# The spare PSUM bank of a state-space stage: its products are taken out one state later

## The chip, the cores and the metric

The kernel runs on one core of a Trainium2 chip. The time is device time in microseconds (us) of one launch, and the number compared is the median of several runs. Five engines with a program each work side by side and meet at semaphores: PE (TensorE, the matrix engine), DVE (VectorE), ACT (ScalarE), POOL (GpSimd) and SP (SyncE), which here only issues DMAs.

## What is computed

Two layers, each with a mixer and a block of experts, on 4096 tokens of width 256. Only the second layer's mixer, a selective state-space scan, is touched. Cut to what matters (`xs`, `z` and the weights come from the stage before):

```python
dt = softplus(xs @ dt_w.T + dt_b)          # 4096 x 512
Bp, Cp = xs @ B_proj_w.T, xs @ C_proj_w.T  # 4096 x 16 each
A = -exp(A_log)                            # 512 x 16
def step(h, inp):                          # over the 4096 tokens
    a = exp(dt_t[..., None] * A)
    b = dt_t[..., None] * B_t[:, None, :] * x_t[..., None]
    h = a * h + b
    y_t = einsum('bdn,bn->bd', h, C_t)
y = (ys + D_param * xs) * silu(z)
x = x + y @ out_proj_w.T
```

## The kernel before

The 4096 tokens are cut into 8 chunks (`NCH`) of 512 (`CH`), and the 512 channels lie on 128 partitions times 4 groups (`KI`). The stage, `mamba`, walks over 8 chunks times 16 states (`NS`), 128 steps numbered `g`, with `c, n = divmod(g, NS)`. "State n" below is the step of state n of a chunk. In each step:

- SP loads the row of B of that state, spread over all partitions (`load_b`, L1718), into one of two buffers. Before it may overwrite one, the gain of two states before must be made.
- POOL makes the gain, dt times x times B (`make_gain`, L1924), for all four groups. It waits for the row of B and for the scans of two states before (its buffers are two).
- ACT makes four decays (`decays`, L1854), one per group, into two PSUM banks by turns, so each waits for the scan of two groups before. After the last scan it copies the last column (`keep_last`, L1859).
- DVE scans the four groups (`scan`, L1970), and multiplies the result with the row of C (`times_c`, L1978).
- PE spreads the next row of C into a bank (`spread_c`, L1774), once the product of this state is done, and adds the product into `ps_y` with an identity matrix (`add`, L1782).

One PSUM bank, `misc`, is spare. In it PE makes the products that the neighbouring chunks need, one job at a time, in the order of a table (`PE_AT`): in state 1 B and C of the next chunk ("bc", L1758), in states 3, 5, 7, 9 the four rate products of the next chunk ("rate", L1747), in 11 and 13 the two halves of the output of the chunk before ("out", L1764). PE begins job n between the addition of state n-1 and the next row of C. A job waits (`misc_free`) until the one before has been taken out.

Who takes them out, all by `job_at(c, n - k)`, k being how many states behind PE's: ACT copies bc (`copy_bc`, L1813) and takes the rates through softplus (`softplus`, L1827 and L1831, k = 0; the exponential and the logarithm, `softplus_log`, L1840 and L1842, k = 1); they stand behind the second decay of the next state and ahead of its third and fourth. DVE adds the output (`add_out`, L1992, k = 0) behind `times_c`. POOL splits C into three bf16 parts (`split_c`, L1894 to L1904, k = 2) and ends the rates (`rates`, L1911 and L1915, k = 3). SP stores B from the copied bank (`store_b`, L1710) in state 4, ahead of that state's row of B.

When a chunk is over, DVE adds the skip term (`finish`, L1985) in state 0 of the next, and POOL multiplies with z (`gate`, L1932) in states 2 to 5, one group in each. SP loads z for them: groups 2 and 3 of the last chunk behind the rows of B of states 3 and 4, and groups 0 and 1 of this chunk behind that of state 5. A z load waits until the gate that last read its buffer is done.

Of the kernel before, what the change touches and what calls it, by code (L numbers as in the profile page):

```python
# [29 lines left out]
NCH = T // CH  # L30
# [1578 lines left out]
def mamba(nc, w, xs_t, z_dram, x_t):  # L1609
# [10 lines left out]
    with Stage(nc, "mb") as s:  # L1620
# [80 lines left out]
        with s.block() as block:  # L1701
            @block.sync
            def _(sp):
                for dst, name in ((ident[:], "ident"), (sel_f32, "sel_c"), (a_log[:], "a_log"), (skip[:], "skip"),
                                  (w_dt[:], "w_dt"), (w_bc[:], "w_bc"), (bias[:], "dt_b"), (w_out[:], "w_out")):
                    sp.dma_start(dst, w[name]).then_inc(w_loaded, 16)

                def store_b(c):
                    sp.wait_ge(bc_copied, c + 1)
                    sp.dma_start(b_dram[:, cols(c)], bc[0:NS, :]).then_inc(b_stored, 16)  # L1710

                def load_b(g):
                    c, n = divmod(g, NS)
                    if n == 0:
                        sp.wait_ge(b_stored, 16 * (c + 1))
                    if g >= RING:
                        sp.wait_ge(gain_ready, g - RING + 1)
                    sp.dma_start(b_row[:, g % RING, :], b_dram[n:n + 1, cols(c)].to_broadcast([P, CH])  # L1718
                                 ).then_inc(b_loaded[g % RING], 16)

                def load_z(c, m):
                    i = c * KI + m
                    if i >= 2:
                        sp.wait_ge(gated, i - 1)
                    sp.dma_start(z[:, m % 2, :], z_dram[m, :, cols(c)]).then_inc(z_loaded[m % 2], 16)

                store_b(0)
                for c in range(NCH):
                    for n in range(NS):
                        if n == 4 and c + 1 < NCH:  # L1730
                            store_b(c + 1)
                        load_b(c * NS + n)
                        if n == 5:
                            load_z(c, 0)
                            load_z(c, 1)
                        if n in (3, 4) and c >= 1:
                            load_z(c - 1, n - 1)
                load_z(NCH - 1, 2)
                load_z(NCH - 1, 3)
# [63 lines left out]
            def _(act):  # L1803
# [64 lines left out]
                for g in range(STATES):  # L1868
                    c, n = divmod(g, NS)
                    decays(g, range(2, KI))  # L1870
                    if g + 1 < STATES:
                        decays(g + 1, range(0, 1))
                    keep_last(g)
                    if g + 1 < STATES:
                        decays(g + 1, range(1, 2))
                    job = job_at(c, n - 1)
                    if job and job[0] == "rate":
                        softplus_log(job[1], job[2])
                    job = job_at(c, n)
                    if job and job[0] == "bc":  # L1880
                        copy_bc(job[1])
                    elif job and job[0] == "rate":
                        softplus(job[1], job[2])

            @block.gpsimd
            def _(pool):
# [50 lines left out]
                for g in range(STATES):  # L1937
                    c, n = divmod(g, NS)
                    make_gain(g)
                    job = job_at(c, n - 2)  # L1940
                    if job and job[0] == "bc":
                        split_c(job[1])
                    job = job_at(c, n - 3)
                    if job and job[0] == "rate":
                        rates(job[1], job[2])
                    if n in (2, 3, 4, 5) and c >= 1:
                        gate(c - 1, n - 2)
# [3 lines left out]
            @block.vector  # L1951
            def _(dve):
                dve.memset(last[:], 0.0).then_inc(zeroed, 1)
                dve.wait_ge(w_loaded, 16 * 8)
                dve.tensor_copy(sel[:], sel_f32).then_inc(sel_ready, 1)
                dve.wait_ge(a_exp, 1)
                dve.tensor_scalar(a_col[:], a_col[:], -1.0, None, ALU.mult).then_inc(a_ready, 1)
                dve.wait_ge(zeroed, 1)
                dve.wait_ge(sel_ready, 1)

                def scan(g):
                    c, n = divmod(g, NS)
                    dve.wait_ge(gain_ready, g + 1)
                    if g >= 1:
                        dve.wait_ge(last_ready, g)
                        dve.wait_ge(ch_ready, g)
                    for m in range(KI):
                        i = g * KI + m
                        dve.wait_ge(decay_ready, i + 1)
                        dve.tensor_tensor_scan(h[:, m, :], decay[:, i % 2, :], gain[:, g % 2, m, :],  # L1970
                                               last[:, n, m:m + 1], ALU.mult, ALU.add).then_inc(h_ready, 1)

                def times_c(g):
                    dve.wait_ge(c_spread, g + 1)
                    dve.wait_ge(h_ready, (g + 1) * KI)
                    if g >= 2:
                        dve.wait_ge(y_added, g - 1)
                    dve.tensor_tensor(ch[:, g % 2], h[:], ps_c[:].unsqueeze(1).to_broadcast([P, KI, CH]),  # L1978
                                      ALU.mult).then_inc(ch_ready, 1)

                def finish(c):
                    dve.wait_ge(y_added, (c + 1) * NS)
                    for m in range(KI):
                        x_c = xs_t[:, m, cols(c)]
                        st = dve.scalar_tensor_tensor(out=x_c, in0=x_c, scalar=skip[:, m:m + 1], in1=ps_y[:, m, :],  # L1985
                                                      op0=ALU.mult, op1=ALU.add)
                    st.then_inc(y_done, 1)

                def add_out(c, m):
                    dve.wait_ge(misc_full, job_number["out", c, m] + 1)  # L1990
                    x_c = x_t[:, m, cols(c)]
                    dve.tensor_tensor(x_c, x_c, misc[:], ALU.add).then_inc(misc_free, 1)  # L1992

                for g in range(STATES):
                    c, n = divmod(g, NS)
                    scan(g)
                    if n == 0 and c >= 1:
                        finish(c - 1)
                    times_c(g)
                    job = job_at(c, n)  # L2000
                    if job and job[0] == "out":
                        add_out(job[1], job[2])
                finish(NCH - 1)
                for m in range(KD):
                    add_out(NCH - 1, m)
# [460 lines left out]
```

## Time and profile before

| | us |
|---|---|
| median of 3 runs | 4406.68 (4405.6 to 4408.85) |
| profiled execution | 4412.75 |
| its span, first to last instruction | 4411.0 |
| state-space stage, first scan to last product | 1019.2 |

The profile is one execution. The granted clock in it is TensorE's: at 1.2 GHz one of these 128x512 f32 additions takes about twice as long as at 2.4 GHz. In the timelines each row is one instruction or a run of equal ones, with its start, how long it took, and in brackets how long the engine had stood idle before it and who released it. Where a wait is for several semaphores, the row names the one that came last by the profile.

### The profile page before, as it was taken

To read this page: it belongs to the slowest core of one execution; us is meant where nothing else is said; L and a number is where in the kernel's file an instruction comes from. 1 tells how busy PE (TensorE), PEld (TensorE's weight loads), DVE (VectorE), ACT (ScalarE), POOL (GpSimd) and SP (SyncE) were. 2 spreads that over 40 slices of the span, in tenths; PEclk is the share of its full clock that TensorE was granted. 3 is DMA by queue.
4 is the path that set the end of the run, shared out by engine and by line. 5 is a ranking of instruction groups with operands and counts; after the bars stand their busy time and mean duration, and the time that the engine had idled before them with its cause. 6 is when DMAs were issued, how large, how long until landed. Compare 5 with 4: busy or idle time off the path is not lost. (4 is left out here: it accounts for less than half of the span.)

```text
span 4411.0 us, 61379 instructions
## 1 busy us (share of the span) xinstructions
PE 3800.8 (86%) x19906; PEld 1928.2 (44%) x19906; DVE 2989.2 (68%) x3917; ACT 2359.5 (53%) x4824; POOL 2261.8 (51%) x2624
## 2 busy tenths in 40 slices
PE   8699999999999999953999999968677777776699
PEld 2333333333333333313988888833233333332266
DVE  5567788788878878823433333347498999999743
ACT  4477777777777777741443333336344444444243
POOL 2434553543322222216777777785576777776400
PEclk8899999999999999976999999979788999998899
DMA  5632232231121122114999999954111111111000
GB/s 184 187 96 74 67 89 57 70 79 47 48 73 52 40 70 57 42 36 138 340 329 327 323 327 323 294 227 167 64 36 38 43 43 43 43 42 42 24 30 24
DMA packets 239648, 511.40 MB, mean 116 GB/s; under 512 B 48525, under 2 KB 118051, under 8 KB 233100
## 3 DMA queue, kind: packets, MB, share of 16 engines
q1 hardware_dynamic: 195676, 422.92, 30.5%
q0 software_dynamic: 39056, 76.24, 5.7%
q10 hardware_dynamic: 4608, 8.39, 0.5%
q8 instruction: 161, 2.64, 0.3%
q14 instruction: 147, 1.20, 0.1%
HBM read 411.17 MB, written 104.60 MB: 117 GB/s over the span
## 5 line engine op out<-in xcount | busy, mean ns | idle before, releaser
L764 DVE TENSOR_REDUCE attn_part_max<-attn_score_q 128x2 f32<-128x1024 f32 (+1 forms) x1152 | 1298.2, 1162 | 307.0 <-PE attn_score_q L1007 204.0
L906 ACT ACTIVATE attn_prob<-attn_score 128x512 f32<-128x512 f32 (+3 forms) x2304 | 1158.6, 566 | 394.2 <-PE attn_score L1045 390.0
L1045 PE MATMUL attn_score<-attn_q_rows,attn_k_rows 99*128 99x512 bf16 (+3 forms) x2304 | 746.3, 365 | 4.1 <-ACT attn_prob L906 4.1
L1924 POOL TENSOR_TENSOR mb_gain<-mb_dtx,mb_b_row 128x2048 f32<-128x2048 f32 x128 | 579.1, 4525 | 285.6 <-DVE mb_h L1970 268.9
L1970 DVE TENSOR_TENSOR_SCAN mb_h<-mb_decay,mb_last,mb_gain 128x512 f32<-128x512 f32 x512 | 617.9, 1266 | 81.9 <-ACT mb_decay L1854 29.6
L1063 PE MATMUL attn_acc<-attn_prob,attn_v_all 128*32 128x512 f32 (+3 forms) x4608 | 623.6, 569 | 4.9 <-DVE attn_part_max L764 4.1
L1854 ACT ACTIVATE mb_decay<-mb_dt,mb_a_col 128x512 f32<-128x512 f32 x512 | 349.8, 686 | 422.4 <-DVE mb_h L1970 419.1
L1782 PE MATMUL mb_ps_y<-mb_ch,mb_ident 128*128 128x512 f32 x1024 | 555.0, 694 | 1.9 <-DVE mb_ch L1978 1.9
L1007 PE MATMUL attn_score_q<-attn_k_rows,attn_q_rows 96*128 96x512 bf16 x1792 | 534.8, 379 | 11.5 <-DVE attn_v_all L755 5.9
L1045 PEld LDWEIGHTS attn_score<-attn_q_rows,attn_k_rows 99*128 99x128 bf16 x2304 | 216.5, 97 | 648.7 <-ACT attn_prob L906 414.8
L1297 PE MATMUL exp_ps_h<-exp_x_k,exp_w_gu 128*128 128x128 f32 x3840 | 483.7, 276 | 0.0
L1297 PEld LDWEIGHTS exp_ps_h<-exp_x_k,exp_w_gu 128*128 128x128 f32 x3840 | 456.7, 193 | 0.1
L1261 DVE TENSOR_TENSOR exp_h_a<-exp_act_a,exp_ps_h 128x128 f32<-128x128 f32 x320 | 92.2, 288 | 452.3 <-ACT exp_act_b L1233 449.6
L659 POOL TENSOR_SCALAR_AFFINE_SELECT attn_prob<-attn_prob 128x128 f32<-128x128 f32 x512 | 131.2, 292 | 502.8 <-ACT attn_prob L906 502.4
L1208 POOL DMA_INDIRECT y_rows<-exp_y,exp_to_row x320 | 325.3, 1016 | 98.9 <-issue 73.1
L1202 POOL DMA_INDIRECT exp_rows<-x_rows,exp_from_row x320 | 309.4, 967 | 105.7 <-issue 85.8
L1782 PEld LDWEIGHTS mb_ps_y<-mb_ch,mb_ident 128*128 128x128 f32 x1024 | 231.6, 226 | 261.9 <-issue 254.7
L1978 DVE TENSOR_TENSOR mb_ch<-mb_h,mb_ps_c 128x2048 f32<-128x2048 f32 x128 | 292.8, 2287 | 11.4 <-issue 0.4
L1774 PE MATMUL mb_ps_c<-mb_c_part,mb_sel 96*128 96x512 bf16 x128 | 54.5, 426 | 282.4 <-DVE mb_ch L1978 280.6
L1232 ACT ACTIVATE exp_act_a<-exp_ps_h 128x128 f32<-128x128 f32 x320 | 88.7, 277 | 388.9 <-PE exp_ps_h L1297 383.0
L730 POOL DMA_INDIRECT slot_meta<-attn_meta,attn_slot x256 | 250.8, 980 | 67.6 <-issue 55.1
L1007 PEld LDWEIGHTS attn_score_q<-attn_k_rows,attn_q_rows 96*128 96x128 bf16 x1792 | 172.9, 98 | 165.0 <-DVE attn_part_max L764 12.1
(274 smaller groups left out, 4930.2 us busy)
## 6 DMA issues: line engine op xcount, KB each, us to landing
exp_w_gu<-in_gate_up SPq DMA_DIRECT2D x320, 512.0 KB
csin_got<-y_rows SPq DMA_DIRECT2D x32, 1024.0 KB
mb_b_row<-b_rows SPq DMA_DIRECT2D x128, 256.0 KB
exp_w_dn<-in_down SPq DMA_DIRECT2D x320, 64.0 KB
num_rows<-attn_acc_sb SPq DMA_DIRECT2D x128, 128.0 KB
attn_half<-num_rows SPq DMA_DIRECT2D x32, 512.0 KB, 6.1
qk_rows<-qkv_part SPq DMA_DIRECT2D x32, 384.0 KB
attn_q_rows<-qk_rows SPq DMA_DIRECT2D x128, 96.0 KB
```

The lines of the kernel that those rows point to most:

```text
L764: dve.tensor_reduce(part_max[:, p % PART_RING, 2 * a:2 * a + 2, q:q + 1], score_q[:, item % 2, :, 0:width], AX_X, ALU.max).then_inc(max_ta ...
L906: act.activation(prob[:, s % 2, r, lo:CH], score[:, item % 3, lo:CH], ACT.Exp, scale=DH ** -0.5).then_inc(score_taken, 1)
L1007: mm = pe.matmul(out, lhs, k_rows[0:ROWS, k0:k0 + CH], start=True, stop=True)
L1045: pe.matmul(score[:, item % 3, lo:CH], k_rows[0:ROWS + 3, k0:k0 + P], q_rows[0:ROWS + 3, p % Q_RING, lo:CH], start=True, stop=True).then_i ...
L1063: mm = pe.matmul(acc[32 * r:32 * r + 32, lo:CH], v_all[:, 4 * q + r, c:c + 32], prob[:, s % 2, r, lo:CH], start=(q == 0 and j > 0), stop=( ...
L1202: pool.indirect_dma_start(out=rows[:, t % RING, :], out_offset=None, in_=xn_dram, in_offset=bass.IndirectOffsetOnAxis(from_row[:, t:t + 1], 0)
L1208: pool.indirect_dma_start(out=yt_dram, out_offset=bass.IndirectOffsetOnAxis(to_row[:, t:t + 1], 0), in_=y[:, t % RING, :], in_offset=None, ...
L1297: mm = pe.matmul(ps_h[:, u, m * P:(m + 1) * P], w_gu[:, v, at:at + P], x_k[:, u, k, :], start=(k == 0), stop=(k == KD - 1))
L1782: mm = pe.matmul(ps_y[:, m, :], ident[:], ch[:, g % 2, m, :], start=(n == 0), stop=(n == NS - 1))
L1854: act.activation(decay[:, i % 2, :], dt[:, c % 2, m, :], ACT.Exp, scale=a_col[:, m, n:n + 1]).then_inc(decay_ready, 1)
L1924: pool.tensor_tensor(gain[:, g % 2], dtx[:, c % 2], b_row[:, g % RING, :].unsqueeze(1).to_broadcast([P, KI, CH]), ALU.mult).then_inc(gain_ ...
L1970: dve.tensor_tensor_scan(h[:, m, :], decay[:, i % 2, :], gain[:, g % 2, m, :], last[:, n, m:m + 1], ALU.mult, ALU.add).then_inc(h_ready, 1)
```

## The change

Every place at which another engine takes a product of PE's, or works on it further, moves by one state: k becomes 1 for the copy, the softplus and the output addition, 2 for the exponential and logarithm, 3 for the split of C and 4 for the end of the rates. The store of B moves from state 4 to state 5. PE's own program and the table `PE_AT` stay.

```diff
                     for n in range(NS):
-                        if n == 4 and c + 1 < NCH:
+                        if n == 5 and c + 1 < NCH:
                             store_b(c + 1)
...
-                    job = job_at(c, n - 1)
+                    job = job_at(c, n - 2)
                     if job and job[0] == "rate":
                         softplus_log(job[1], job[2])
-                    job = job_at(c, n)
+                    job = job_at(c, n - 1)
                     if job and job[0] == "bc":
                         copy_bc(job[1])
...
-                    job = job_at(c, n - 2)
+                    job = job_at(c, n - 3)
                     if job and job[0] == "bc":
                         split_c(job[1])
-                    job = job_at(c, n - 3)
+                    job = job_at(c, n - 4)
                     if job and job[0] == "rate":
                         rates(job[1], job[2])
...
-                    job = job_at(c, n)
+                    job = job_at(c, n - 1)
                     if job and job[0] == "out":
                         add_out(job[1], job[2])
```

On ACT, at the first job of the stage (chunk 0, state 1): four decays and the copy of the last column make a state, then the copy of B and C.

```order
 L1854 ACTIVATE mb_decay<-mb_dt,mb_a_col 128x512 x4
 L1859 ACTIVATE mb_last<-mb_h 128x4
+L1854 ACTIVATE mb_decay<-mb_dt,mb_a_col 128x512 x4
+L1859 ACTIVATE mb_last<-mb_h 128x4
 L1854 ACTIVATE mb_decay<-mb_dt,mb_a_col 128x512
 L1813 ACTIVATE mb_bc<-mb_misc 128x512
```

One more state stands ahead of the copy; all jobs behind it keep their distance to it and move along.

On DVE, at the end of chunk 1, the second output addition (L1992) and the skip addition of the next chunk (L1985):

```order
 L1978 TENSOR_TENSOR mb_ch<-mb_h,mb_ps_c 128x2048
 L1970 SCALAR_TENSOR_TENSOR mb_h<-mb_decay,mb_last,mb_gain 128x512 x4
-L1978 TENSOR_TENSOR mb_ch<-mb_h,mb_ps_c 128x2048
-L1970 SCALAR_TENSOR_TENSOR mb_h<-mb_decay,mb_last,mb_gain 128x512 x4
 L1985 SCALAR_TENSOR_TENSOR xs_t<-xs_t,mb_skip,mb_ps_y 128x512 x4
 L1978 TENSOR_TENSOR mb_ch<-mb_h,mb_ps_c 128x2048
```

One state fewer lies between the output additions and the skip addition.

On POOL, in chunk 1 from the gain of state 2 (L1924) to that of state 5, before:

```order
1738 L1932 TENSOR_TENSOR xs_t<-xs_t,mb_z 128x512
1739 L1924 TENSOR_TENSOR mb_gain<-mb_dtx,mb_b_row 128x2048
1740 L1894 CAST mb_c_part<-mb_bc 96x512
1741 L1896 TENSOR_TENSOR mb_bc_rest<-mb_bc,mb_c_part 96x512
1742 L1898 CAST mb_bc_mid<-mb_bc_rest 96x512
1743 L1900 TENSOR_TENSOR mb_bc_low<-mb_bc_rest,mb_bc_mid 96x512
1744 L1902 COPY mb_c_part<-mb_bc_mid 32x512
1745 L1904 COPY mb_c_part<-mb_bc_low 32x512
1746 L1932 TENSOR_TENSOR xs_t<-xs_t,mb_z 128x512
1747 L1924 TENSOR_TENSOR mb_gain<-mb_dtx,mb_b_row 128x2048
```

And of the change, the same place:

```order
1738 L1932 TENSOR_TENSOR xs_t<-xs_t,mb_z 128x512
1739 L1924 TENSOR_TENSOR mb_gain<-mb_dtx,mb_b_row 128x2048
1740 L1932 TENSOR_TENSOR xs_t<-xs_t,mb_z 128x512
1741 L1924 TENSOR_TENSOR mb_gain<-mb_dtx,mb_b_row 128x2048
1742 L1894 CAST mb_c_part<-mb_bc 96x512
1743 L1896 TENSOR_TENSOR mb_bc_rest<-mb_bc,mb_c_part 96x512
1744 L1898 CAST mb_bc_mid<-mb_bc_rest 96x512
1745 L1900 TENSOR_TENSOR mb_bc_low<-mb_bc_rest,mb_bc_mid 96x512
1746 L1902 COPY mb_c_part<-mb_bc_mid 32x512
1747 L1904 COPY mb_c_part<-mb_bc_low 32x512
1748 L1932 TENSOR_TENSOR xs_t<-xs_t,mb_z 128x512
```

The six instructions of the split now stand behind the gain of state 4, with two gates (L1932) ahead of them and two behind.

## Rows read from the trace of the kernel before

**Rows 1.** The profile page: the span, with the number of instructions.

```profile
span 4411.0 us, 61379 instructions
```

**Rows 2.** Stretches, the stage: us, then busy time and instructions of each engine.

```profile
3143.00:4162.20 1019.20, 744.73 (x1536) 308.77 (x1536) 936.73 (x682) 435.97 (x757) 711.27 (x253) 0.88 0.13 41
```

**Rows 3.** Timeline of DVE in the stage: start, us, engine, line, operation, tiles.

```profile
3250.30 4.81 DVE L1970 TENSOR_TENSOR_SCAN mb_h<-mb_decay,mb_last,mb_gain 128x512 f32<-128x512 f32 x4 [0.20 <-DVE mb_ch L1978]
...
3257.69 4.81 DVE L1970 TENSOR_TENSOR_SCAN mb_h<-mb_decay,mb_last,mb_gain 128x512 f32<-128x512 f32 x4 [0.20 <-DVE mb_ch L1978]
...
3292.48 2.46 DVE L1970 TENSOR_TENSOR_SCAN mb_h<-mb_decay,mb_last,mb_gain 128x512 f32<-128x512 f32 x2 [0.34 <-ACT mb_decay L1854]
...
3342.07 2.29 DVE L1978 TENSOR_TENSOR mb_ch<-mb_h,mb_ps_c 128x2048 f32<-128x2048 f32 x1
```

**Rows 4.** Waits of DVE in the stage: us in total, times, longest.

```profile
DVE mb_h L1970 <- ACT mb_decay L1854: 29.6, 24, 2.4
...
DVE x_t L1992 <- PE mb_misc L1764: 17.1, 9, 2.8
DVE xs_t L1985 <- PE mb_ps_y L1782: 0.7, 1, 0.7
```

**Rows 5.** Waits of ACT in the stage, same columns.

```profile
ACT mb_mag L1827 <- PE mb_misc L1747: 77.4, 28, 4.5
```

**Rows 6.** Timeline of all engines around one rate job.

```profile
3350.96 3.60 PE L1747 MATMUL mb_misc<-xs_t,mb_w_dt 128*128 128x512 f32 x8
...
3351.95 2.46 DVE L1970 TENSOR_TENSOR_SCAN mb_h<-mb_decay,mb_last,mb_gain 128x512 f32<-128x512 f32 x2 [0.20 <-DVE mb_ch L1978]
...
3354.39 0.38 PE L1774 MATMUL mb_ps_c<-mb_c_part,mb_sel 96*128 96x512 bf16 x1
...
3354.59 0.69 ACT L1827 ACTIVATE mb_mag<-mb_misc,mb_bias 128x512 f32<-128x512 f32 x1 [4.41 <-PE mb_misc L1747]
...
3356.70 2.46 DVE L1970 TENSOR_TENSOR_SCAN mb_h<-mb_decay,mb_last,mb_gain 128x512 f32<-128x512 f32 x2 [2.29 <-ACT mb_decay L1854]
...
3359.31 0.67 ACT L1854 ACTIVATE mb_decay<-mb_dt,mb_a_col 128x512 f32<-128x512 f32 x1
...
3361.74 4.81 DVE L1970 TENSOR_TENSOR_SCAN mb_h<-mb_decay,mb_last,mb_gain 128x512 f32<-128x512 f32 x4 [0.20 <-DVE mb_ch L1978]
```

**Rows 7.** Timeline of PE: the C row and the addition before that job.

```profile
3344.41 0.61 PE L1774 MATMUL mb_ps_c<-mb_c_part,mb_sel 96*128 96x512 bf16 x1 [3.39 <-DVE mb_ch L1978]
3344.82 6.31 PE L1782 MATMUL mb_ps_y<-mb_ch,mb_ident 128*128 128x512 f32 x8
```

**Rows 8.** Timeline of DVE: an output addition.

```profile
3371.72 0.69 DVE L1992 TENSOR_TENSOR x_t<-x_t,mb_misc 128x512 f32<-128x512 f32 x1 [2.79 <-PE mb_misc L1764]
```

**Rows 9.** Tile mb_misc: instructions, their shortest, median and longest ns.

```profile
L1747 PE MATMUL mb_misc<-xs_t,mb_w_dt x224: 592/593/593, 3173.3 to 3989.4; 128*128 128x512 f32 x112
```

**Rows 10.** Timeline of POOL in chunk 1, from the gain of state 3.

```profile
3287.24 4.53 POOL L1924 TENSOR_TENSOR mb_gain<-mb_dtx,mb_b_row 128x2048 f32<-128x2048 f32 x1 [4.08 <-DVE mb_h L1970]
3291.74 0.61 POOL L1894 CAST mb_c_part<-mb_bc 96x512 bf16<-96x512 f32 x1
...
3296.89 1.27 POOL L1932 TENSOR_TENSOR xs_t<-xs_t,mb_z 128x512 f32<-128x512 f32 x1
3298.12 4.51 POOL L1924 TENSOR_TENSOR mb_gain<-mb_dtx,mb_b_row 128x2048 f32<-128x2048 f32 x1
3302.60 1.26 POOL L1932 TENSOR_TENSOR xs_t<-xs_t,mb_z 128x512 f32<-128x512 f32 x1
...
3308.31 1.25 POOL L1932 TENSOR_TENSOR xs_t<-xs_t,mb_z 128x512 f32<-128x512 f32 x1
3313.63 4.52 POOL L1924 TENSOR_TENSOR mb_gain<-mb_dtx,mb_b_row 128x2048 f32<-128x2048 f32 x1 [4.07 <-DVE mb_h L1970]
```

**Rows 11.** Timeline of SP's queue: B rows issued from state 6 on.

```profile
3309.95 15.60 SPq L1718 DMA_DIRECT2D mb_b_row<-b_rows  x4
```

**Rows 12.** Timeline of DVE: the skip addition that waited.

```profile
3410.10 2.72 DVE L1985 SCALAR_TENSOR_TENSOR xs_t<-xs_t,mb_skip,mb_ps_y 128x512 f32<-128x512 f32 x4 [0.68 <-PE mb_ps_y L1782]
```

## Prediction

> **What bounds the kernel now.** I read the page first: the profiled execution spans 4411.0 us [rows 1]. The diff touches only the state-space stage, so I then asked for the busy times from its first scan to its last product: 1019.2 us, in which DVE (VectorE) is busy 936.7, PE (TensorE) 744.7, POOL (GpSimd) 711.3 and ACT (ScalarE) 436.0 [rows 2]. DVE is the bound. A state that nobody disturbs takes it 7.39 us (scan to scan, 3250.30 to 3257.69): four scans, 4.90, then the product with C, 2.49, the gap of 0.20 between a product and the next scan counted in [rows 3]. So whatever DVE does not wait for is off the path. DVE's waits in the stage come next [rows 4]: 29.6 us in 24 waits for a decay from ACT, 17.1 us in 9 waits of the output addition (L1992) for PE, 0.7 us in one wait of the skip addition (L1985) for PE. ACT's longest wait that is not for DVE is the softplus (L1827) waiting for PE's rate product, 77.4 us in 28 waits [rows 5], one per job.
>
> Rows 6 and 7 show one such state. DVE ends a product at T = 3344.36 [rows 3]. PE begins to add the product into ps_y at 3344.82 at the low clock (6.31 us for eight matmuls) [rows 7], so the rate job starts only at 3350.96 = T + 6.60, and PE goes on to the C row at 3354.39 [rows 6]. ACT stands in front of its softplus until 3354.59; the next decay is queued behind it, so DVE stands 2.29 us before its third scan. The output jobs do the same to DVE directly: at 3371.72 it had waited 2.79 us [rows 8]. Of the 14 output additions before the last chunk's end 9 waited [rows 4]; before the other 5 PE's addition ran at the high clock and the job came sooner.
>
> **The change, part by part.** PE's program is the same, row for row; the consumers come one state later.
>
> Softplus and copy of B and C (ACT). They are now taken after the scans of state n+1, a whole state of 7.39 us after the place where ACT waited at most 4.5 us [rows 5]. The wait goes, and with it DVE's 29.6 us. A DVE wait costs a little more than its row: from 3351.95 to 3361.74, the scan starts before and after the wait, are 9.79 us, 2.40 over the 7.39, where the row says 2.29 [rows 6]. So 24 x 0.11 = 2.6 us more. Together 32.2 us. What is next on ACT? The scans of this state end at 3356.70 + 2.46 = 3359.16 and ACT's decay behind them runs from 3359.31 to 3359.98, so the two softplus instructions, 0.69 each, would be done about 2.3 us behind the scans [rows 6]. The decay that follows can't start before DVE's first scan of the next state ends, at 2.54 + 1.26 = 3.8 us. Hidden, with 1.5 us to spare. Log and exponential move along into a state that has no softplus.
>
> Output addition (DVE). It moves behind the product of the next state. It still costs about 0.4 us of DVE each, as before; the 9 waits of 17.1 us go, with about 0.05 us each on top: 17.5 us. Gain so far 32.2 + 17.5 = 49.7 us.
>
> The spare bank is held one state longer. Is that a new wait for PE? The release now comes at 2.3 us behind the scans of state n+1 (ACT), that is, just when DVE's product of that state ends, or 0.7 us later (DVE's addition). PE can't begin job n+2 before it has added that same product: 3.6 us of matmuls at the high clock, behind a start of 0.4. Margin 3 us: nothing.
>
> PE itself. Without the waits two states take 14.78 us, and PE has in them, from T: late addition and start 6.60, job 3.43, C row and fast addition 3.8, together 13.8. It keeps up, and the C row for the product at T + 12.49 (0.20 + 4.90 + 2.49 + 4.90) is ready at T + 10.4.
>
> Split of C (POOL) and the store and load of B (SyncE's queue). This is the part that costs. The split goes from state 3 to state 4. Let E be the end of the scans of state 2, 3292.48 + 2.46 = 3294.94 in chunk 1 [rows 3]. Today the split is done while POOL has time; the gates and SyncE follow: gate 3 ends at 3309.56, and only then may the z load and, queued behind it on SyncE, the row of B for state 6 be issued, at 3309.95 [rows 10, 11]. It is used at 3313.63, 3.68 us later; the row names DVE as the releaser, but the scans that it needs had ended at E + 2 x 7.39 = 3309.7, so it was the DMA. After the change POOL does from E: 0.11 start, gain of state 4 4.50, split 5.15, gate 1.23, gain of state 5 4.48, gate 1.25 (starts of rows 10), ending at E + 16.7. Issue E + 17.1, landing E + 20.8, gain of state 6 done E + 25.3. DVE wants it at E + 2.57 + 3 x 7.39 = E + 24.7. So DVE waits some 0.7 us, 0.8 with what a wait costs besides. It does so in chunks 1 to 6 (chunk 0 has no gates, chunk 7 no split): 6 x 0.8 = 4.8 us lost. The bounds: 0 if the row lands in 3.0 us, 9 us if it lands in 4.4; I take 3.68, the row's own time. The rate products of POOL also go one state later (7, 9, 11, 13 instead of 6, 8, 10, 12), where each has a gain of 4.5 and 2.6 of its own inside 7.39: hidden, and the last is done two states before chunk c+1 begins. The store of B is released earlier than needed.
>
> For that load the Trainium skill ("DMA: Bandwidth & Descriptors", section "Anatomy of one DMA — SWDGE (gpsimd) path") gives about 2.0 us fixed and the bytes at 436 GB/s, an estimate of 2.6 us for 256 KB, though for another issuing engine. By it the row lands at E + 19.7 and DVE never waits: gain 49.7, time 4357. The trace does not agree, 3.68 us with a z load just ahead, so I keep the row.
>
> **Sum.** 49.7 - 4.8 = 44.9 us. The profiled execution took 4412.75 us, 6.1 above the median of the timed runs; all terms are differences inside the stage, so I take them off the median: 4406.7 - 44.9 = 4361.8, rounded 4362.
>
> **Rivals.**
> 1. The B row comes in time, or POOL's spans are shorter than they look: no new wait, 4406.7 - 49.7 = 4357. (The page's rule named above would give this.) For: the miss is 0.7 us out of 25. Against: where the use of that row could be read against its issue it came 3.68 us after [rows 10, 11].
> 2. PE's clock falls differently. Now additions take 3.6 us at the high clock and 5.3 to 6.3 otherwise, and the one at the chunk's end once made the skip addition wait 0.68 us [rows 12]. With shorter states it may do so at each of seven boundaries, for 0.7 to 2 us, 5 to 14 us in all: 4367 to 4376. For: the phases shift. Against: PE will idle less, and the low clock followed an idle stretch of 3.39 us [rows 7].
> 3. Slower. All 224 rate matmuls ran at the high clock, 592 or 593 ns [rows 9], always right behind an addition. If the jobs ran at 1.2 GHz, one would take 6.9 us instead of 3.4: the C row would come at T + 6.60 + 6.9 + 0.6 = T + 14.1, 1.6 us after DVE wants it, in 49 states: 78 us lost against 50 won, 4435. It decides when a job takes over 5.5 us. Nothing in the rows shows it.
> 4. It does only part of what it says: some consumer still waits (a PE that has fallen behind by a state), and half the gain stays: about 4382; where all of it stays, 4407.
>
> **Chances.** Forecast 0.53 (4359 to 4366), rival 1 0.22, rival 2 0.15, rival 3 0.03, rival 4 0.07 (0.04 of it partial, 0.03 no change). The forecast, rival 1 and rival 2 make 0.90; with a margin for the run's own spread of about 2 us the range 4354 to 4375 holds them but for the far ends. Faster by over 0.2% (8.8 us, about what a measurement can tell from no change) 0.94, within 0.2% 0.03, slower 0.03.
>
> **What would show it.** DVE's waits for ACT's decay and for PE at L1992 gone inside the stage; ACT's wait at L1827 and L1813 gone; the stage some 45 us shorter at the same DVE busy time; six short waits of DVE for POOL's gain, one in each of chunks 1 to 6, at the seventh state, with POOL waiting for the DMA of mb_b_row before it. It would be wrong if PE waited for ACT or DVE at a job, if the rate matmuls ran over 600 ns, or if DVE waited for the C row.

## The result, and the profile after

The changed kernel takes 4366.47 us in the median of 4 runs (4365.01 to 4370.27); the kernel before, on the same chip, 4406.84 (4 runs). The ratio is 0.9909, interval 0.9892 to 0.9926. That is 40.4 us faster where 44.9 were forecast, 4.5 us above the forecast of 4362 and inside the range. The profiled execution took 4370.27 us, its span is 4368.5, where it was 4411.0 [rows 1].

The window of the stage, first scan to last product; the columns are length and then busy time (and instructions) of PE, PE's weight loads, DVE, ACT and POOL, the clock, DMA share and GB/s:

```profile
3142.00:4119.40 977.40, 735.13 (x1535) 304.06 (x1535) 933.73 (x682) 435.15 (x757) 710.88 (x253) 0.90 0.14 42
```

The same window before is in [rows 2]. DVE's work is the same within 3 us, and the stage is 1019.0 - 977.45 = 41.5 us shorter (3143.12 to 4162.11 before, 3142.01 to 4119.46 after). So all of the gain is inside the stage, and it is idle time of DVE. DVE's waits there (total, times, longest):

```profile
DVE mb_h L1970 <- POOL mb_gain L1924: 34.4, 7, 28.7
DVE mb_h L1970 <- DVE mb_ch L1978: 21.9, 107, 0.6
DVE xs_t L1985 <- PE mb_ps_y L1782: 4.6, 7, 0.7
DVE mb_ch L1978 <- issue: 0.4, 1, 0.4
```

Against [rows 4]: the 24 waits for a decay and the 9 of the output addition are gone. 28.7 of the 34.4 us is one idle stretch ahead of the first scan, so it lies outside the stage as it is measured here, and the kernel before has it as well (28.8); the other 5.7 are six waits for a gain, in chunks 1 to 6. The second row is the gap of 0.20 between a product and the next scan, a part of the 7.39. The third is new in size: seven waits where there was one. ACT's waits in the stage are now all for DVE, the 77.4 us of [rows 5] are gone:

```profile
ACT mb_decay L1854 <- DVE mb_h L1970: 482.8, 383, 7.4
ACT mb_last L1859 <- DVE mb_h L1970: 62.5, 128, 1.7
```

A job in all engines' timeline (start, length, engine): PE makes the rate product at 3305.61, a state passes, and at 3314.17 ACT takes it with no idle time ahead. All 224 rate matmuls still took 592 or 593 ns [rows 9].

```profile
3305.61 3.60 PE L1747 MATMUL mb_misc<-xs_t,mb_w_dt 128*128 128x512 f32 x8
...
3313.50 2.29 DVE L1978 TENSOR_TENSOR mb_ch<-mb_h,mb_ps_c 128x2048 f32<-128x2048 f32 x1
3313.56 0.67 ACT L1854 ACTIVATE mb_decay<-mb_dt,mb_a_col 128x512 f32<-128x512 f32 x1
3314.17 0.67 ACT L1827 ACTIVATE mb_mag<-mb_misc,mb_bias 128x512 f32<-128x512 f32 x1
```

The new wait for a gain in chunk 3, in DVE's timeline and then POOL's and SP's:

```profile
3543.51 2.29 DVE L1978 TENSOR_TENSOR mb_ch<-mb_h,mb_ps_c 128x2048 f32<-128x2048 f32 x1
3546.00 4.81 DVE L1970 TENSOR_TENSOR_SCAN mb_h<-mb_decay,mb_last,mb_gain 128x512 f32<-128x512 f32 x4 [0.20 <-DVE mb_ch L1978]
3550.90 2.29 DVE L1978 TENSOR_TENSOR mb_ch<-mb_h,mb_ps_c 128x2048 f32<-128x2048 f32 x1
3554.51 4.81 DVE L1970 TENSOR_TENSOR_SCAN mb_h<-mb_decay,mb_last,mb_gain 128x512 f32<-128x512 f32 x4 [1.32 <-POOL mb_gain L1924]
```

```profile
3544.10 1.29 POOL L1932 TENSOR_TENSOR xs_t<-xs_t,mb_z 128x512 f32<-128x512 f32 x1
3549.93 4.54 POOL L1924 TENSOR_TENSOR mb_gain<-mb_dtx,mb_b_row 128x2048 f32<-128x2048 f32 x1 [4.55 <-DMA mb_b_row<-b_rows]
```

```profile
3539.71 6.02 SPq L1725 DMA_DIRECT2D mb_z<-z_gate  x2
3545.78 13.52 SPq L1718 DMA_DIRECT2D mb_b_row<-b_rows  x4
```

The gate at 3544.10 ends at 3545.39; only then does the z load go, and the row of B at 3545.78. It is used at 3549.93, 4.15 us after its issue. The gain takes 4.54 us from there, and DVE stands idle for it for 1.32 us.

### The profile page after: what moved, and what is told of

Read it like the earlier page. It is cut to its first block and busy times, and to the rows that moved or that the text cites. A ratio compares the mean times of both kernels' runs of the same rounds, so it can differ in the third digit from the quotient of the medians.

```text
span 4368.5 us, 61372 instructions
## 1 busy us (share of the span) xinstructions
PE 3790.6 (87%) x19899; PEld 1921.3 (44%) x19906; DVE 2985.5 (68%) x3917; ACT 2359.4 (54%) x4824; POOL 2263.8 (52%) x2624
## 3 DMA queue, kind: packets, MB, share of 16 engines
q8 instruction: 162, 2.65, 0.3%
## 5 line engine op out<-in xcount | busy, mean ns | idle before, releaser
L1924 POOL TENSOR_TENSOR mb_gain<-mb_dtx,mb_b_row 128x2048 f32<-128x2048 f32 x128 | 579.0, 4526 | 248.8 <-DVE mb_h L1970 219.4
L1970 DVE TENSOR_TENSOR_SCAN mb_h<-mb_decay,mb_last,mb_gain 128x512 f32<-128x512 f32 x512 | 615.3, 1264 | 56.3 <-POOL mb_gain L1924 34.4
L1782 PE MATMUL mb_ps_y<-mb_ch,mb_ident 128*128 128x512 f32 x1024 | 544.4, 682 | 3.9 <-DVE mb_ch L1978 3.9
L1774 PE MATMUL mb_ps_c<-mb_c_part,mb_sel 96*128 96x512 bf16 x128 | 54.5, 425 | 248.4 <-DVE mb_ch L1978 246.5
```

The source lines that it names most:

```text
L1782: mm = pe.matmul(ps_y[:, m, :], ident[:], ch[:, g % 2, m, :], start=(n == 0), stop=(n == NS - 1))
L1924: pool.tensor_tensor(gain[:, g % 2], dtx[:, c % 2], b_row[:, g % RING, :].unsqueeze(1).to_broadcast([P, KI, CH]), ALU.mult).then_inc(gain_ ...
```

## The experiments

The runs came in three sets, each on one chip beside the kernel before on the same chip: e1 to e4, e5 to e8, and e9 with the two repeats. The ratios are to that kernel before, not to the 4406.84. A kernel's time around the stage differs by several us from one execution to the next (the first scan began anywhere from 3138.1 to 3151.6 us), while the stage of the two kernels that were profiled twice repeated within 0.6 us. In the profiles, all that is not the stage took between 3381.5 and 3397.1 us. So the length of the stage, from one profiled execution each, is the sharper measure; the ratio of the timed runs stands beside it.

The two don't agree everywhere. For e2, e6, e7 and e8 the stage is shorter by 16.6, 52.0, 32.6 and 42.1 us, and the intervals of the timed runs end at 11.9, 51.1, 28.7 and 41.0 us; in the other runs the stage's figure is inside the interval, but always above its middle. The kernel before was profiled only once, so whether its stage is at times shorter than 1019.0, or the rest of the launch takes back a part of the gain, is not shown. For e4, e5 and e6 the intervals of the ratios overlap with that of the change: that they are better than the change rests on the stages.

What a wait costs is read more exactly from the distance between the first scans of two states that follow each other, 7.39 us where nothing disturbs. Before, the states with a wait for a decay exceed that by 32.6 us in all and the 14 states with an output addition by 22.9; each state 0 with a skip addition takes 9.82 us, and 10.62 where that addition waits. After, the outputs exceed it by 4.4 us (0.31 for each addition), the six states ahead of a late gain by 4.5, and state 0 takes 10.54 to 10.61 us at all seven boundaries.

| kernel | ratio to before (95%) | stage, us | DVE's waits in it: decay / output (L1992) / gain, less the start / skip (L1985) |
|---|---|---|---|
| before | 1 | 1019.0 | 29.6 / 17.1 / 0 / 0.7 |
| after | 0.9909 (0.9892-0.9926) | 977.45 | 0 / 0 / 5.7 / 4.6 |
| after, again (r1_after) | 0.9917 (0.9900-0.9934) | 976.9 | 0 / 0 / 7.4 / 2.7 |
| e1_rates | 0.9975 (0.9960-0.9989) | 1002.0 | 4.9 / 22.3 / 0 / 4.5 |
| e2_outputs | 0.9985 (0.9973-0.9996) | 1002.4 | 25.2 / 0 / 0 / 6.7 |
| e3_all_but_bc | 0.9918 (0.9904-0.9931) | 980.8 | 5.8 / 0 / 0 / 5.9 |
| e4_z_later | 0.9906 (0.9890-0.9921) | 973.1 | 0 / 0 / 0 / 5.0 |
| e5_skip_later | 0.9910 (0.9893-0.9927) | 972.8 | 0 / 0 / 7.1 / 0 |
| e6_both | 0.9901 (0.9884-0.9918) | 967.0 | 0 / 0 / 0 / 0 |
| e6_both, again (r2_both) | 0.9897 (0.9879-0.9916) | 967.0 | 0 / 0 / 0 / 0 |
| e7_split_even_later | 0.9952 (0.9935-0.9969) | 986.4 | 0 / 0 / 16.9 / 2.7 |
| e8_fill | 0.9923 (0.9907-0.9939) | 976.9 | 0 / 0 / 7.4 / 2.7 |
| e9_two_later | 0.9929 (0.9909-0.9948) | 982.9 | 0 / 0 / 6.5 / 0.7, C row 10.9 |

The theory: the gain is DVE's old waits, less a late row of B behind the split of C, less a late last addition at each chunk's boundary. The main rivals: the gain comes from the clock or from one part alone; the gain waits are plain load of POOL and not the order of SP's queue; the boundary waits come from the clock that an idle PE is left with.

### Which part brings the gain

Only the rates one state later (against the kernel before):

```diff
-                    job = job_at(c, n - 1)
+                    job = job_at(c, n - 2)
                     if job and job[0] == "rate":
                         softplus_log(job[1], job[2])
...
-                    elif job and job[0] == "rate":
+                    job = job_at(c, n - 1)
+                    if job and job[0] == "rate":
                         softplus(job[1], job[2])
...
-                    job = job_at(c, n - 3)
+                    job = job_at(c, n - 4)
                     if job and job[0] == "rate":
                         rates(job[1], job[2])
```

> Of the change only ACT's softplus, exponential and logarithm and POOL's end of the rates come one state later; copy and split of B and C, the store of B and the output addition stay where the kernel before has them. Theory A (the terms of the prediction add up): DVE's 17 waits behind rate jobs go, 25.2 us by the trace and 0.11 each on top, 27 us; the output waits (17 us in 9) and the waits behind the copy of B and C (4.5 us in 7) stay; DVE never waits for POOL's gain inside the stage, since the split stays. About 4380 us. Theory B (the rate waits only cover what PE owes, so that it falls behind and the wait comes back as a longer wait at the output additions or for the row of C): 4390 us or more.

Measured: ratio 0.9975, the stage 17.0 us shorter, not 27. DVE's waits (a line is one further down behind the edit):

```profile
DVE x_t L1993 <- PE mb_misc L1764: 22.3, 12, 2.8
DVE mb_h L1971 <- ACT mb_decay L1854: 4.9, 7, 1.4
DVE xs_t L1986 <- PE mb_ps_y L1782: 4.5, 5, 1.8
```

The rates' waits went as they should: the seven that stay are those of the copy of B and C. But the output additions wait 12 times in place of 9 and the skip additions 5 times in place of 1, 9.0 us more in all. 29.6 - 4.9 = 24.7, and 17 x 0.11 on top, less 9.0, is 17.6. So theory A has the rate part right (by the distances of the states it is 26.9 us), and theory B is right in that a part of it comes back as waits further on.

Only the outputs one state later (against the kernel before):

```diff
-                    job = job_at(c, n)
+                    job = job_at(c, n - 1)
                     if job and job[0] == "out":
```

> Of the change only DVE's output addition comes one state later. Theory A: the 9 waits of DVE at the output addition go, 17.5 us, the 24 for ACT stay near 29.6 us: about 4389 us. If the skip addition's waits at the chunk boundaries of the changed kernel (4.6 us in 7) come from the output part, because PE then gets less busy time per state ahead of the boundary or a shorter way to it, they show here already, and it is 4393 us. Theory B (the wait moves to the next place where DVE meets PE): 4400 us or more.

Measured: 0.9985, the stage 16.6 us shorter. The output waits are gone, those for a decay are 25.2 us in 22, and the skip additions wait 6.7 us in 5. The timed runs show less, 1.8 to 11.9 us. The two parts alone sum to 33.6.

Both edits together; copy, split and store of B and C stay where the kernel before has them:

> Rates and output additions one state later, copy, split and store of B and C as in the kernel before. Theory A: 27 + 17.5 = 44.5 us less, minus about 4 us of new waits at the chunk boundaries, no wait of DVE for a gain: about 4366 us, the same as the full change, which wins the waits behind the copy (5.3 us) and pays 5.7 us for the late rows of B. Theory B (the late rows of B don't come from the split's place but from POOL's later rates or from shorter states alone): DVE still waits about 0.9 us for the gain of state 6 in each of chunks 1 to 6, and it is 4371 us.

Measured: 0.9918, the stage 38.2 us shorter, 4.6 more than the sum. By the distances of the states, the output waits that e1 lengthened are gone (5.3 us) and the longer skip waits count once and not twice (4.8), while at the decays the two parts alone had freed 5.5 us more than both together. No gain waits outside the start:

```profile
DVE mb_h L1971 <- POOL mb_gain L1925: 29.1, 1, 29.1
...
DVE xs_t L1986 <- PE mb_ps_y L1782: 5.9, 7, 1.8
DVE mb_h L1971 <- ACT mb_decay L1854: 5.8, 7, 1.5
```

So the gain waits belong to moving the copy and the split of B and C. That part brings 980.8 - 977.45 = 3.4 us: it frees 6.6 us (5.8 in rows) at the decays, pays 4.5 for the late gains, and the skip waits were 1.3 us shorter. The skip waits, however, are there without it.

### The waits for a gain

The z loads of groups 0 and 1 behind the row of B of state 7 and not of state 5 (from here on the diffs are against the changed kernel):

```diff
-                        if n == 5:
+                        if n == 7:
                             load_z(c, 0)
```

> The full change, and the two z loads of the current chunk are issued behind the row of B of state 7 and not of state 5, so that SyncE's queue does not stand before the row of state 6 until the last gate is done. Theory A (queue): the six waits of DVE for POOL's gain, 5.7 us, go: about 4360 us, and the DMA waits of POOL in those chunks too. Theory B (POOL itself is too late, by its work or by slower instructions): the six waits stay at 0.8 us or more each, 4366 us.

Measured: the stage 973.1, 4.3 less, and POOL never waits for a DMA. DVE, then POOL:

```profile
DVE mb_h L1970 <- POOL mb_gain L1924: 28.8, 1, 28.8
DVE mb_h L1970 <- DVE mb_ch L1978: 23.2, 113, 0.6
DVE xs_t L1985 <- PE mb_ps_y L1782: 5.0, 6, 1.6
```

```profile
POOL mb_gain L1924 <- DVE mb_h L1970: 244.1, 113, 5.8
```

POOL's work is the same, so it was no load of POOL's: the row of B stood in SP's queue behind a z load that waited for a gate. Six rows of 5.7 us cost 4.5 because each includes the 0.20 gap, which is now back (113 gaps for 107): 5.7 - 6 x 0.2 = 4.5. The skip waits were 0.2 us longer here, and 4.3 is left.

The edit takes away two things at once, though. The late row of B was not only issued late: the z load goes 0.37 us ahead of it and the row of state 7 0.47 us behind it, so 768 KB are under way together. By the DMA packets in the trace of the kernel before, a row of B that goes alone has all landed 2.65 to 3.09 us after its issue (84 rows, median 2.84); the late rows of the changed kernel were used 3.62 to 4.15 us after theirs. Issued at E + 17.1, in the prediction's terms, and landed 2.9 us later, the row would let the gain be done at E + 24.5, and DVE wants it at E + 24.7: an estimate, but by it the order of the queue alone would not have made DVE wait. No run separates the two.

The other way, with the split one more state later:

```diff
-                    job = job_at(c, n - 3)
+                    job = job_at(c, n - 4)
                     if job and job[0] == "bc":
                         split_c(job[1])
```

> The full change with POOL's split of C one more state later, in state 5 behind the gain of that state and ahead of the last gate. Theory A (the last gate ends late, and the row of B of state 6 stands behind it on SyncE's queue): from the end of the scans of state 2, E, the gain of state 5 starts at E + 7.5, split and gate end at E + 18.5, the row of B lands at E + 22.5 to 23, the gain is done at E + 27 to 27.5, 2.3 to 2.8 us after E + 24.7. So six waits of 2.3 to 2.8 us where there were six of 0.8 to 1.3, the stage some 10 us longer, 987 us. Theory B (the waits come from POOL's total work ahead of state 6, which stays the same): they stay near 0.9 us.

Measured: 986.4, 9 us longer, with 16.9 us in six waits. Chunk 3 on DVE and on POOL:

```profile
3562.46 3.63 DVE L1970 TENSOR_TENSOR_SCAN mb_h<-mb_decay,mb_last,mb_gain 128x512 f32<-128x512 f32 x3 [3.00 <-POOL mb_gain L1924]
```

```profile
3551.38 0.61 POOL L1904 COPY mb_c_part<-mb_bc_low 32x512 bf16<-32x512 bf16 x1
3552.07 1.27 POOL L1932 TENSOR_TENSOR xs_t<-xs_t,mb_z 128x512 f32<-128x512 f32 x1
3557.91 8.99 POOL L1924 TENSOR_TENSOR mb_gain<-mb_dtx,mb_b_row 128x2048 f32<-128x2048 f32 x2 [4.57 <-DMA mb_b_row<-b_rows]
```

The same chain: the split delays the gate, the gate the z load, that the row of B (issued at 3553.73, used at 3557.91, 4.18 us), and that the gain. A later split makes it longer: the late gains cost 11.2 us more than in the change, and four skip waits in place of seven give 2.3 back.

### The waits at the chunk's boundary

PE's additions around the boundary of chunks 2 and 3 in the changed kernel (timeline of PE, in brackets its idle time), and DVE's skip addition behind them:

```profile
3498.00 0.39 PE L1774 MATMUL mb_ps_c<-mb_c_part,mb_sel 96*128 96x512 bf16 x1 [3.56 <-DVE mb_ch L1978]
3498.23 5.29 PE L1782 MATMUL mb_ps_y<-mb_ch,mb_ident 128*128 128x512 f32 x8
3505.78 0.40 PE L1774 MATMUL mb_ps_c<-mb_c_part,mb_sel 96*128 96x512 bf16 x1 [2.26 <-DVE mb_ch L1978]
3506.00 5.29 PE L1782 MATMUL mb_ps_y<-mb_ch,mb_ident 128*128 128x512 f32 x8
```

```profile
3505.84 4.81 DVE L1970 TENSOR_TENSOR_SCAN mb_h<-mb_decay,mb_last,mb_gain 128x512 f32<-128x512 f32 x4 [0.20 <-DVE mb_ch L1978]
3511.33 2.72 DVE L1985 SCALAR_TENSOR_TENSOR xs_t<-xs_t,mb_skip,mb_ps_y 128x512 f32<-128x512 f32 x4 [0.68 <-PE mb_ps_y L1782]
```

The last addition took 5.29 us, so it ended at 3511.29, and the scans at 3510.65: 0.68 us of waiting. At 3.60 us nobody would have waited. Before, six of seven last additions took 3.60, behind 1.95 to 1.99 us of idling; after, all seven took 5.1 to 5.3, six of them behind 2.26 us. The output addition of job 13, which costs DVE 0.31 us, now stands right ahead of state 15's scan, and that fits the 0.30 us between the two.

That the clock of the last addition decides over the wait holds in every profile with this order of DVE: of 70 boundaries 24 had an addition of 3.60 us and no wait, and 46 one of 4.87 to 6.26 us and a wait. How many of the seven run at the low clock changes, however, between two executions of the same kernel (7 and 5 for the change), and e1_rates had 5 behind the same idle time as the kernel before, which had 1 in its one profile. So a part of the step from 1 to 7 may be no more than the one execution that was profiled before.

The product of state 0 ahead of the skip addition:

```diff
+                    times_c(g)
                     if n == 0 and c >= 1:
                         finish(c - 1)
-                    times_c(g)
```

> The full change, and DVE makes the first product with C of a chunk ahead of the skip addition of the chunk before, so that PE's last addition of that chunk has 2.3 us more. Theory A (the seven waits of the skip addition, 4.6 us, are PE's late last addition and nothing else): they go, PE's first addition of the new chunk starts 2.7 us later and hides that, the stage is 977.4 - 4.6 = 973 us, about 4362 us in all. Theory B (PE is at its limit around the boundary, so that delaying its first addition only moves the wait to the row of C or to the bank of the next job): the stage stays at 977 us.

Measured: 972.8, 4.7 less; DVE never waits for PE. PE now waits for the skip addition, at no cost:

```profile
3524.03 6.07 PE L1782 MATMUL mb_ps_y<-mb_ch,mb_ident 128*128 128x512 f32 x8 [2.33 <-DVE xs_t L1985]
```

The 4.6 us of waits go, and 0.8 that they cost beyond their rows. The new order itself is worth little: state 0 takes 9.74 us, and 9.82 in the old order without a wait, 0.6 in seven. Against that the gain waits were 1.3 us longer: 4.6 + 0.8 + 0.6 - 1.3 = 4.7.

> The full change with both: z loads behind the row of B of state 7, and the product ahead of the skip addition. Theory A (two independent waits): no wait of DVE is left between the first scan and the last product but the 0.2 us gaps, the stage is 977.4 - 5.7 - 4.6 - 0.6 = 967 us, about 4355 us in all, the fastest version. Theory B (they cover each other): 971 us or more.

Measured, with both the z loads and the order of product and skip addition changed: 967.0 us, 10.5 less than the change. DVE's waits, all of them:

```profile
DVE mb_h L1970 <- POOL mb_gain L1924: 28.4, 1, 28.4
DVE mb_h L1970 <- DVE mb_ch L1978: 21.7, 106, 0.6
DVE mb_ch L1978 <- issue: 0.4, 1, 0.4
```

Nothing is left but the start and the gap. The 10.5 us are 4.5 for the gains, 5.4 for the skip waits and 0.6 for the order; the expectation met the length with slightly other terms (5.7, 4.6 and 0.6). Against the kernel before the stage is 52.0 us shorter: by the distances of the states 32.6 at the decays, 18.4 at the outputs (22.86 - 4.43) and 1.4 in the states 0, less 0.4 elsewhere.

To see whether PE's idling sets the clock of the last addition, PE makes one more product in the spare bank behind the addition of state 14, which nobody reads. Its two calls are four matmuls in the trace:

```diff
                     if job_at(c, n):
                         spare_bank(job_at(c, n))
+                    if n == NS - 1 and c + 1 < NCH:
+                        pe.wait_ge(misc_free, ...)
+                        for k in range(2):
+                            pe.matmul(misc[:], w_bc[:, k, :], xs_t[:, k, cols(c + 1)], start=(k == 0), stop=(k == 1))
```

> The full change, and PE fills the idle stretch ahead of the last row of C of a chunk with four matmuls into the free spare bank (1.7 us at the high clock) whose result nobody reads. Theory A (the last addition of a chunk runs at the low clock, 5.3 us, because PE idled before it): it now runs in 3.6 us at six or seven of the seven boundaries, and the skip addition's waits of 0.6 to 0.7 us go; the stage is 973 us. Theory B (the clock at that place does not hang on this stretch): the addition stays at 5.3 us and the waits stay, or grow by what the matmuls delay it; the stage stays at 977 us or more.

Measured: the stage 976.9, so theory A's 973 did not come, with 4 skip waits of 2.7 us. The changed kernel run again had 5 of 2.7 us (below). But the edit did not close the idle stretch, it only shortened it, from 3.96 to 2.24 us where state 14's addition ran at the high clock:

```profile
3387.01 1.88 PE L1797 MATMUL mb_misc<-xs_t,mb_w_bc 128*128 128x512 f32 x4
3391.14 0.38 PE L1774 MATMUL mb_ps_c<-mb_c_part,mb_sel 96*128 96x512 bf16 x1 [2.25 <-DVE mb_ch L1982]
3391.35 5.29 PE L1782 MATMUL mb_ps_y<-mb_ch,mb_ident 128*128 128x512 f32 x8
```

At four boundaries 2.24 or 2.25 us of idling were left, and the last addition took 5.29 us; at the other three 1.94, 0.55 and 0.54 us, and it took 3.60. That agrees with a clock that hangs on the idling, but 2.26 us stood ahead of additions at either clock elsewhere, so it doesn't prove it.

### A state more

Rates and outputs two states behind PE, the copy of B and C as in the change:

```diff
-                    job = job_at(c, n - 2)
+                    job = job_at(c, n - 3)
                     if job and job[0] == "rate":
                         softplus_log(job[1], job[2])
...
-                    elif job and job[0] == "rate":
+                    job = job_at(c, n - 2)
+                    if job and job[0] == "rate":
                         softplus(job[1], job[2])
...
-                    job = job_at(c, n - 4)
+                    job = job_at(c, n - 5)
                     if job and job[0] == "rate":
                         rates(job[1], job[2])
...
-                    job = job_at(c, n - 1)
+                    job = job_at(c, n - 2)
                     if job and job[0] == "out":
```

> The full change, with softplus and output addition two states behind PE's job and not one (exponential and logarithm three, end of the rates five); the copy and split of B and C stay one later. Now the bank is released only after PE has come to its next job. Theory A (what the prediction said of the bank's margin: it is 3 us with one state, and gone with two): PE waits for ACT or DVE at each of its rate and output jobs that follow another; the job then starts 2.3 us behind the scans (ACT) or 3.1 (DVE), and the row of C comes at 6.2 to 7.0 us where DVE wants it at 7.4, so at the high clock no DVE wait and a stage near 977 us; where the job runs at the low clock (6.9 us) DVE waits 2.4 us, up to 67 us in all. I expect PE's waits to show and some DVE waits, 980 to 1000 us. Theory B (the bank's release never matters): no PE wait for misc_free, 977 us.

Measured: 982.9 us, 6 longer than the change. Waits of PE, then of DVE:

```profile
PE mb_misc L1747 <- ACTq L1835: 54.0, 21, 3.2
PE mb_misc L1764 <- DVE x_t L1993: 29.1, 7, 4.2
PE mb_misc L1764 <- ACTq L1835: 16.2, 6, 3.2
```

```profile
DVE mb_ch L1979 <- PE mb_ps_c L1774: 10.9, 15, 2.3
```

The bank is now released only when the next job should start. One such place on PE:

```profile
3468.60 5.40 PE L1747 MATMUL mb_misc<-xs_t,mb_w_dt 128*128 128x512 f32 x8 [3.23 <-ACTq L1835]
3473.84 0.38 PE L1774 MATMUL mb_ps_c<-mb_c_part,mb_sel 96*128 96x512 bf16 x1
3474.06 3.60 PE L1782 MATMUL mb_ps_y<-mb_ch,mb_ident 128*128 128x512 f32 x8
```

PE stood 3.23 us for the softplus, the job behind that took 5.40 us where others take 3.60, part of it at the low clock, and the C row came 0.37 us late for DVE. In the changed kernel PE begins the next job 3.12 us or more after the bank has been released, which is the margin of 3 us that the prediction gave to one state. With two states none is left: 34 waits of PE. The C row's waits cost DVE 10.9 us in 15; the stage is only 6 us longer, since one skip addition waited here (0.7 us) and not seven or five.

### The change and the best version on one chip

> The changed kernel once more, on the same chip as the next one, to have both against each other. 4366 us, stage 977 us; the seven waits for the gain (one of them at the stage's start) and the seven of the skip addition as in its first profile. If these waits differ by more than 2 us, single profiles say less than they seem to.

> Z loads behind the row of B of state 7 and the product ahead of the skip addition, the same kernel as e6_both, beside r1_after on one chip. Theory A: stage 967 us, 10 us below r1_after in the profile and 8 to 12 in the medians. Theory B (time outside the stage moves with it and eats the gain): medians within 4 us.

Beside each other the change took 4368.86 us (6 runs, 4360.97 to 4372.56) and the version of e6_both 4362.19 (5 runs, 4353.23 to 4363.96), 0.9917 and 0.9897 of the kernel before. The stages were 976.9 and 967.0. The version beats the change by 10 us in the stage; the medians differ by 6.7, and the intervals of their ratios overlap. The boundaries and the late row of B in the changed kernel, this time:

```profile
DVE mb_h L1970 <- POOL mb_gain L1924: 35.7, 7, 28.3
...
DVE xs_t L1985 <- PE mb_ps_y L1782: 2.7, 5, 0.7
```

Six of the seven are the late gains, less the 28.3 us of the start. So both small terms move from one execution to the next: 5.7 and 7.4 for the gain, 4.6 and 2.7 at the boundary.

## Why the prediction was right, point by point

**The waits that go, 49.7 us.** Right. All 33 are gone, and by the distances of the states they were worth 51.0 us: 32.6 at the decays, where 32.2 were put, and 18.4 at the outputs, where 17.5 were put; an output addition costs 0.31 us when nobody waits, where 0.4 were put. e6_both, in which nothing takes their place, bears it out with 52.0 us, of which 1.4 are the states 0 and -0.4 smaller terms. The 0.11 us put on each wait for a decay fits, in e3_all_but_bc too: 23.8 + 17 x 0.11 + 17.1 + 0.5 less 5.2 at the boundaries is 38.1, measured 38.2.

**No new wait at the spare bank; PE keeps up.** Right at one state: PE never waits for ACT or for an output addition in the stage, and the smallest margin was 3.12 us. The first thing to fail with more distance is this margin, as e9_two_later shows.

**The late row of B, 4.8 us.** Right in place, number and cause: six waits, in chunks 1 to 6, with POOL waiting for the DMA ahead of them. Six rows of 0.79 to 1.32 us make 5.7, of which 4.5 are loss, since a row takes in the gap. POOL's part of the sum is exact: E is 3528.65 in chunk 3 of the changed kernel, and the gate ends at 3545.39, which is E + 16.7. Two errors nearly cancel: a wait was taken to cost 0.1 more than its row, where it costs 0.2 less; and the load took 3.62 to 4.15 us, 3.79 on average, not 3.68. That 4.8 met 4.5 this closely is partly luck, since the same six waits cost 6.2 us in r1_after. e4_z_later and e7_split_even_later show the chain by taking it away and by lengthening it. The estimate of 2.6 us that the prediction worked out from the Trainium skill ("DMA: Bandwidth & Descriptors", section "Anatomy of one DMA — SWDGE (gpsimd) path"), by which DVE would not wait, is not what this load took, 3.62 to 4.15 us from issue to use. It is near what a row of B takes when it goes alone, 2.65 to 3.09 us. The prediction took the row's own time in this place and so had the company of the z load and the next row in it, without naming it.

**The boundary, put at nothing.** This is the term that was mis-sized: the main case left rival 2 out, and its mechanism came, at the low end. Seven waits of 0.6 to 0.7 us make 4.6 in the rows and cost 5.4 by the distances of the states, 0.8 of which was there before: 4.6 lost. The step that failed is the one that counted what stands behind the output additions only up to "about 0.4 us of DVE": an addition that moves behind the product of state 14 stands ahead of state 15's scan, and what waits for the last addition of a chunk was not followed in the order, though the rows had it [rows 12]. The reason given against rival 2, that PE will idle less, holds for the stage as a whole (PE's waits for DVE went from 280.6 to 246.5 us) but not at this place: ahead of the last addition the idle time rose from 1.96 to 2.26 us. That the low clock of the last addition is what makes DVE wait is shown by the rows; that the moved output addition is what brings the low clock is not, because the skip additions wait in e1_rates too, in which no output addition moved. Why the clock is low there stays open.

**The sum.** 51.0 - 4.5 - 4.6 = 41.9 us, less 0.4 in smaller terms; the stage is 41.5 shorter, the median 40.4. 4366.47 is inside the range but just above the band of 4359 to 4366 that had the chance of 0.53, and just below that of rival 2: what came is the forecast and the low end of rival 2 together. Rival 1 (no new wait) fails by the six gain waits. Rival 3 (slower jobs) fails by the 592 ns. Rival 4 (only part works) fails by the waits gone. What rival 3 describes does happen one state further out, in e9_two_later: jobs slow to 5.40 us and DVE waits for the C row, 6 us of the 41 are lost, and the rest stays. There PE had first waited for the bank, which rival 3 didn't think of.

## What to carry to other kernels

When a consumer moves, follow in the order of every queue what it now stands ahead of, above all in one that both waits and issues: here a z load that waited for a gate kept an independent row of B back, and moving the z load behind two more rows removed the waits without any faster work. Read a load's time in the company that it will have: the same 256 KB took under 3.1 us alone and up to 4.6 between two others. Waits share time, so parts tried alone don't add: two parts of 17.0 and 16.6 us made 38.2 together. And a distance between producer and consumer has a best value where one buffer is shared: 0, 1 and 2 states gave stages of 1019, 977 and 983 us (the 2 for rates and outputs alone).

## What the runs showed of the hardware

The same idle time of PE ahead of the last addition did not give the same clock. Two boundaries of the kernel before, in the timeline of PE; ahead of both, the row of C of state 15 came behind 4.23 us of idling and the addition after it took 5.29 us:

```profile
3404.55 0.38 PE L1774 MATMUL mb_ps_c<-mb_c_part,mb_sel 96*128 96x512 bf16 x1 [1.96 <-DVE mb_ch L1978]
3404.77 5.29 PE L1782 MATMUL mb_ps_y<-mb_ch,mb_ident 128*128 128x512 f32 x8
...
3657.56 0.38 PE L1774 MATMUL mb_ps_c<-mb_c_part,mb_sel 96*128 96x512 bf16 x1 [1.96 <-DVE mb_ch L1978]
3657.78 3.60 PE L1782 MATMUL mb_ps_y<-mb_ch,mb_ident 128*128 128x512 f32 x8
```

In e1_rates 1.96 us of idling stood ahead of 5.29 us four times and 2.00 us ahead of 3.60. Over the 91 boundaries of all profiles, the last addition took 3.60 us in all 4 places behind 0.5 to 1.3 us of idling, in 23 of 44 behind 1.9 to 2.8, and in 2 of 43 behind 3.65 or 3.96. What decides it in between stays open; e8_fill did not settle it.

A load of 256 KB from SP's queue with a second one right ahead and a third right behind took 3.62 to 4.61 us from issue to use in the two profiles of the changed kernel; alone, in the kernel before, such a row had landed after 2.65 to 3.09 us.
